# Last stage placed inside the experts' block, with paired statistics and an earlier first half of rows

**Trace summary.** How to read it: one execution, slowest core, us unless ns; L and a number is a source line. 1 busy time by engine, 2 the same in 40 slices (tenths; PEclk the granted TensorE clock), 3 DMA queues, 4 the chain that set the end, 5 groups by cost and what they waited for, 6 DMA issues and landing times. The chain is left out here.

```text
span 1173.8 us, 23343 instructions
## 1 busy us (share of the span) xinstructions
PE 953.1 (81%) x8707; PEld 767.7 (65%) x8739; DVE 830.2 (71%) x2082; ACT 534.5 (46%) x974; POOL 480.7 (41%) x405
## 2 busy tenths in 40 slices
PE   5999999999898889999999962501899999999900
PEld 4676667666676678777787751300688888889800
DVE  5688888888989689888888753377555665545326
ACT  4334334334576455666556544700344444444314
POOL 1112222211444255655665632102366667655234
PEclk9999999999999999999999985755899999999965
DMA  7100000000000000000000004601245445453155
GB/s 273 47 1 0 0 0 0 0 1 1 1 0 0 1 2 3 2 2 0 0 0 0 1 2 143 213 0 37 92 109 109 104 86 101 113 113 50 23 122 191
DMA packets 51870, 56.99 MB, mean 49 GB/s; under 512 B 11491, under 2 KB 43748, under 8 KB 51812
## 3 DMA queue, kind: packets, MB, share of 16 engines
q1 hardware_dynamic: 37938, 37.98, 9.8%
q0 software_dynamic: 12288, 17.05, 8.6%
q10 hardware_dynamic: 1586, 1.19, 0.3%
HBM read 35.09 MB, written 21.10 MB: 48 GB/s over the span
## 5 line engine op out<-in xcount | busy, mean ns | idle before, releaser
L148 POOL TENSOR_TENSOR ln_rstd<-ln_var,ln_mhalf 128x4 f32<-128x4 f32 x64 | 69.0, 1078 | 297.5 <-DVE ln_var L142 276.2
L1733 POOL DMA_INDIRECT acc_dram<-moe_o,moe_mine x64 | 107.4, 1678 | 111.6 <-ACT moe_o L1807 94.5
L1995 DVE TENSOR_TENSOR moe_h<-bank,moe_gate 128x512 f32<-128x512 f32 x64 | 44.2, 691 | 99.9 <-PE bank L87 99.9
L1724 POOL DMA_INDIRECT moe_got<-z_dram,moe_mine x64 | 71.5, 1118 | 89.6 <-DVE moe_mine L1960 70.4
L1106 POOL TENSOR_TENSOR hh_feat<-hh_ex,hh_rtot 128x1024 f32<-128x1024 f32 x32 | 61.9, 1935 | 107.6 <-DVE hh_rtot L1323 107.6
L85 PE MATMUL bank<-moe_rh,moe_wl 128*128 128x512 f32 x256 | 102.0, 398 | 1.5 <-issue 1.5
L86 PE MATMUL bank<-moe_rl,moe_wh 128*128 128x512 f32 x256 | 100.5, 393 | 0.0
L87 PE MATMUL bank<-moe_rh,moe_wh 128*128 128x512 f32 x256 | 100.4, 392 | 0.0
L1817 ACT ACTIVATE moe_gate<-bank 128x512 f32<-128x512 f32 x64 | 38.3, 598 | 84.9 <-PE bank L87 84.9
L85 PE MATMUL bank<-moe_wh,moe_hl 128*128 128x256 f32 x256 | 72.9, 285 | 0.0
L87 PE MATMUL bank<-moe_wh,moe_hh 128*128 128x256 f32 x256 | 72.4, 283 | 0.0
(11 more groups left out here) (290 smaller groups left out, 2970.7 us busy)
## 6 DMA issues: line engine op xcount, KB each, us to landing
moe_raw<-in_w SPq DMA_DIRECT2D x24, 512.0 KB, 4.9
x<-in_x SPq DMA_DIRECT2D x8, 512.0 KB, 12.5
z_dram<-moe_o SPq DMA_DIRECT2D x8, 512.0 KB, 3.3
acc_dram<-moe_zeros SPq DMA_DIRECT2D x8, 512.0 KB, 4.2
cl_y<-acc_dram SPq DMA_DIRECT2D x8, 512.0 KB, 4.6
out<-cl_y SPq DMA_DIRECT2D x8, 512.0 KB, 2.9
moe_got<-z_dram,moe_mine POOLq DMA_INDIRECT x64, 2.9
acc_dram<-moe_o,moe_mine POOLq DMA_INDIRECT x64, 3.8
```

The costliest lines, as they stand in the source:

```text
L148: pool.tensor_tensor(self.rstd[:, :], self.var[:, :], self.mhalf[:, :], ALU.pow).then_inc(rstd_ready, 1)
L1724: pool.indirect_dma_start(got[:, e % 2, j, :], None, s.z_dram, rows_of(e, j))\
L1733: pool.indirect_dma_start(s.acc_dram, rows_of(e, j), o[:, j, :], None, compute_op=ALU.add)\
L1995: nc.vector.tensor_tensor(h[:, q % 2, :], bank[4 + q % 2][:, :], gate[:, q % 2, :], ALU.mult)\
```

**Old kernel.**

| | us |
|---|---|
| median of 3 runs (1176.25 to 1180.27) | 1178.96 |
| profiled execution, its own time | 1175.64 |
| profiled execution, span | 1173.8 |
| TensorE busy in the span | 953.1 (81%) |
| VectorE busy | 830.2 (71%) |
| ScalarE busy | 534.5 (46%) |
| GpSimd busy | 480.7 (41%) |

**Reference program.**

```python
scores = softmax(xt @ wg)                                # xt: 4096 x 256, the normalised tokens
top_scores, sel = top_k(scores.T, 1024)                  # 1024 tokens for each of 8 experts
routed = xt[token_idx] * top_scores.reshape(-1, 1)
h = silu(routed @ w1[e]) * (routed @ w3[e])              # hidden 512
routed_out = h @ w2[e]
out = zeros_like(xt).at[token_idx].add(routed_out)       # sums over the experts
x = x + layernorm(out)                                   # the last stage
```

**Patch.** The function `close` and its block are gone. `close_layer` lays out the same stage after the experts' buffers have been released, and each engine's part of it is called at the end of that engine's part in the experts' block; SyncE starts it with a wait on the semaphore of the scatters. Batch 0 is loaded in four parts, and all loads are issued without waits between them. The statistics are taken for groups of batches, and the last batch is added and stored in two halves. In the last expert, the output rows of the first half are made after chunk q = 5, and copied ahead of the gate of q = 6, in place of after q = 7.

```diff
-    def whole_stats(self, nc, steps, var_ready, twice=False, minus=False):
+    def whole_stats(self, nc, steps, var_ready, twice=False, minus=False, n=TT):
+        st, dif, total, cv, sq, v, mean, var = (a[:, 0:n] for a in (
+            self.st, self.dif, self.sum, self.cv, self.sq, self.v, self.mean, self.var))
...
+def close_layer(nc, s, out, ctx, summed):
+    x = s.x
...
+    groups = [(0,), (1, 2), (3, 4), (5, 6), (7,)]
+    norms = [Norm(sb, f"_{n}", 2 * TT) for n in range(2)]
...
+    PARTS = [(b, 0, TT) for b in range(B - 1)] + [(B - 1, 0, TT // 2), (B - 1, TT // 2, TT)]
+
+    def sync(sp):
+        summed(sp)
+        for t in range(TT):
+            sp.dma_start(tiles(y, 0, t, t + 1), acc_rows[:, t, :]).then_inc(first_in[t], 16)
+        for b in range(1, B):
+            sp.dma_start(batch_of(y, b).rearrange("p (t c) -> p t c", t=TT), acc_rows[:, TT * b:TT * b + TT, :])\
+                .then_inc(y_in[b - 1], 16)
+        for n, (b, t0, t1) in enumerate(PARTS):
+            sp.wait_ge(x_ready, n + 1)
+            sp.dma_start(out_rows[:, TT * b + t0:TT * b + t1, :],
+                         tiles(y, b, t0, t1).rearrange("p (t c) -> p t c", c=D)).then_inc(x_out, 16)
+        sp.wait_ge(x_out, 16 * len(PARTS))
+
+    def scalar(act):
+        for n, g in enumerate(groups):
+            act.wait_ge(shift_ready, n + 1)
+            for b in g:
+                for t in range(TT):
+                    norms[n % 2].scaled(nc, tile_of(y, b, t), tile_of(y, b, t), place[b][1] + t).then_inc(normed, 1)
+
+    def gpsimd(pool):
+        for norm in norms:
+            pool.memset(norm.mhalf[:, :], -0.5).then_inc(fill, 1)
+        pool.wait_ge(fill, 2)
+        for n, g in enumerate(groups):
+            pool.wait_ge(var_ready, n + 1)
+            if n >= 2:
+                pool.wait_ge(normed, TT * (groups[n - 2][-1] + 1))
+            norms[n % 2].root_shift(pool, rstd_ready, n + 1, shift_ready, TT * len(g))
+
+    def vector(dve):
...
+        stats(0)
+        stats(1)
+        add(0)
+        stats(2)
+        add(1)
+        add(2)
+        stats(3)
+        add(3)
+        stats(4)
+        add(4)
+        add(5)
+        add(6)
+        for b, t0, t1 in PARTS[B - 1:]:
+            add(b, t0, t1)
...
+        space.close()
+        last_stage = close_layer(nc, s, out, ctx, lambda eng: eng.wait_ge(added, 16 * BLK * NE))
         block = ctx.enter_context(nc.Block())
...
             pool.wait_ge(added, ADDS * NE)
+            last_stage.gpsimd(pool)
...
             def body(e, par, i, first=False, listed=True, last=False):
                 for q in range(NH):
+                    if last and q == HC + 2:
+                        move_o(e, 0)
                     act.wait_ge(h1_done, NH * e + q + 1)
...
                 high(e, NH - 1)
-                move_o(e, 0)
                 if not last:
+                    move_o(e, 0)
                     for half in range(2):
                         move_rT(e + 1, half, bank)
                 move_o(e, 1)
...
-                pe.wait_ge(hl_ready, NH * e + HC)
-                out(e, par, 0)
+                    if last and q == HC + 1:
+                        pe.wait_ge(hl_ready, NH * e + HC)
+                        out(e, par, 0)
                 if not last:
+                    pe.wait_ge(hl_ready, NH * e + HC)
+                    out(e, par, 0)
                     pe.wait_ge(gate_ready, NH * e + NH)
...
-        moe(nc, s, w)
-        close(nc, s, w, out)
+        moe(nc, s, w, out)
```

More of the change, by code:

```diff
@@ L99, with __init__ @@
 class Norm:
-    def __init__(self, sb, tag=""):
+    def __init__(self, sb, tag="", TT=TT):
         sb = lambda n, shape, sb=sb: sb(n + tag, shape)
@@ L126, in tile_stats @@
         steps.did(nc.vector.bn_stats(self.st[:, t, :], tile))
-    def whole_stats(self, nc, steps, var_ready, twice=False, minus=False):
+    def whole_stats(self, nc, steps, var_ready, twice=False, minus=False, n=TT):
+        st, dif, total, cv, sq, v, mean, var = (a[:, 0:n] for a in (
+            self.st, self.dif, self.sum, self.cv, self.sq, self.v, self.mean, self.var))
         steps.settle()
-        steps.did(nc.vector.tensor_tensor(self.dif[:, :], self.st[:, :, 1], self.st[:, :, 4], ALU.subtract))
-        steps.did(nc.vector.tensor_tensor(self.sum[:, :], self.st[:, :, 1], self.st[:, :, 4], ALU.add))
-        steps.did(nc.vector.tensor_tensor(self.cv[:, :], self.st[:, :, 2], self.st[:, :, 5], ALU.add))
+        steps.did(nc.vector.tensor_tensor(dif, st[:, :, 1], st[:, :, 4], ALU.subtract))
+        steps.did(nc.vector.tensor_tensor(total, st[:, :, 1], st[:, :, 4], ALU.add))
+        steps.did(nc.vector.tensor_tensor(cv, st[:, :, 2], st[:, :, 5], ALU.add))
@@ L134, in whole_stats @@
         steps.settle()
-        steps.did(nc.vector.tensor_tensor(self.sq[:, :], self.dif[:, :], self.dif[:, :], ALU.mult))
-        steps.did(nc.vector.tensor_scalar(self.mean[:, :], self.sum[:, :], -0.5 if minus else 0.5, None, ALU.mult))
+        steps.did(nc.vector.tensor_tensor(sq, dif, dif, ALU.mult))
+        steps.did(nc.vector.tensor_scalar(mean, total, -0.5 if minus else 0.5, None, ALU.mult))
         steps.settle()
-        steps.did(nc.vector.scalar_tensor_tensor(out=self.v[:, :], in0=self.sq[:, :], scalar=D / 4.0,
-                                                 in1=self.cv[:, :], op0=ALU.mult, op1=ALU.add))
+        steps.did(nc.vector.scalar_tensor_tensor(out=v, in0=sq, scalar=D / 4.0, in1=cv, op0=ALU.mult, op1=ALU.add))
@@ L140, in whole_stats, with root @@
         steps.settle()
         a, e = (1 + EPS, EPS * EPS) if twice else (1.0, EPS)
-        nc.vector.tensor_scalar(self.var[:, :], self.v[:, :], a / D, e, ALU.mult, ALU.add).then_inc(var_ready, 1)
+        nc.vector.tensor_scalar(var, v, a / D, e, ALU.mult, ALU.add).then_inc(var_ready, 1)
     STATS_STEPS = TT + 6
[L146 to L152, removed]
+    def root(self, pool, rstd_ready, n=TT):
+        pool.tensor_tensor(self.rstd[:, 0:n], self.var[:, 0:n], self.mhalf[:, 0:n], ALU.pow).then_inc(rstd_ready, 1)
@@ L153, in root_shift @@
+    def root_shift(self, pool, rstd_ready, at, shift_ready, n=TT):
+        self.root(pool, rstd_ready, n)
         pool.wait_ge(rstd_ready, at)
-        pool.tensor_tensor(self.shift[:, :], self.mean[:, :], self.rstd[:, :], ALU.mult).then_inc(shift_ready, 1)
+        pool.tensor_tensor(self.shift[:, 0:n], self.mean[:, 0:n], self.rstd[:, 0:n], ALU.mult).then_inc(shift_ready, 1)
     def scaled(self, nc, out, in_, t):
@@ L1562, in hedgehog_layer, with stats, add @@
     return pr
+class CloseProgram:
+    pass
+def close_layer(nc, s, out, ctx, summed):
+    x = s.x
+    sb = lambda n, shape: ctx.enter_context(nc.sbuf_tensor("cl_" + n, shape, F32))
+    sem = lambda n: ctx.enter_context(nc.semaphore("cl_" + n))
+    y = sb("y", [P, B * TT * D])
+    groups = [(0,), (1, 2), (3, 4), (5, 6), (7,)]
+    norms = [Norm(sb, f"_{n}", 2 * TT) for n in range(2)]
+    place = {b: (n, i * TT) for n, g in enumerate(groups) for i, b in enumerate(g)}
+    first_in, y_in = [sem(f"first_in{t}") for t in range(TT)], [sem(f"y_in{b}") for b in range(1, B)]
+    fill, x_out, var_ready, rstd_ready, shift_ready, normed, x_ready = (
+        sem(n) for n in ("fill", "x_out", "var_ready", "rstd_ready", "shift_ready", "normed", "x_ready"))
+    acc_rows = s.acc_dram.rearrange("(g p) c -> p g c", p=P)
+    out_rows = out.rearrange("b (t p) c -> p (b t) c", p=P)
+    tiles = lambda v, b, t0, t1: v[:, (b * TT + t0) * D:(b * TT + t1) * D]
+    p = CloseProgram()
+    PARTS = [(b, 0, TT) for b in range(B - 1)] + [(B - 1, 0, TT // 2), (B - 1, TT // 2, TT)]
[27 more added lines that the diff above has]
+    def vector(dve):
+        steps = s.steps.on(dve)
+        def stats(n):
+            if n >= 2:
+                dve.wait_ge(shift_ready, n - 1)
+            else:
+                dve.wait_ge(fill, 2)
+            for b in groups[n]:
+                for t in range(TT):
+                    if b == 0:
+                        dve.wait_ge(first_in[t], 16)
+                    elif t == 0:
+                        dve.wait_ge(y_in[b - 1], 16)
+                    norms[n % 2].tile_stats(nc, steps, tile_of(y, b, t), place[b][1] + t)
+            norms[n % 2].whole_stats(nc, steps, var_ready, minus=True, n=TT * len(groups[n]))
+        def add(b, t0=0, t1=TT):
+            dve.wait_ge(normed, TT * b + t1)
+            nc.vector.tensor_tensor(tiles(y, b, t0, t1), tiles(y, b, t0, t1), tiles(x, b, t0, t1), ALU.add)\
+                .then_inc(x_ready, 1)
+        stats(0)
[12 more added lines that the diff above has]
+            add(b, t0, t1)
+    p.sync, p.scalar, p.gpsimd, p.vector = sync, scalar, gpsimd, vector
+    return p
@@ L1570, with moe @@
 W32 = CAP // 32
-def moe(nc, s, w):
+def moe(nc, s, w, out):
     x, norms, bank, ident = s.x, s.moe_norms, s.bank, s.ident
@@ L1584, in moe @@
     with ExitStack() as ctx:
-        sb = lambda n, shape, d=F32: ctx.enter_context(nc.sbuf_tensor("moe_" + n, shape, d))
```

(5 more changed lines are left out.)

**Outcome.** Run time went down by 0.85%.

The changed kernel takes 1167.17 us (median of 4 runs, 1166.72 to 1169.0) against 1178.3 us before (median of 4). The medians lie 11.1 us apart. The ratio is 0.9915 with a 95% interval of 0.9897 to 0.9934, which is 10.0 us of 1178.3 (7.8 to 12.1). The profiled execution took 1167.03 us with a span of 1165.2 us.

The account below looks back on a forecast made before the run. The change was taken to act on the tail behind the last expert's matmuls: scatters, block end, last stage. Terms -5.0 + 0.4 - 1.5 - 4 - 1 = -11.1 us took 1178.96 to 1168 us, range 1163.5 to 1172.5.

Parts of the forecast that it names:

- The common block: Between the last scatter's landing and the last stage's first load: one block in place of two removes about 5.0 us.
- Putting out the first half of rows sooner: Last expert: four scatters leave about 5.5 us earlier, but TensorE idles 2.1 us and the end comes about 0.4 us later.
- the second half sets the end: Last expert's scatters: the second half of rows decides the end, so sending the first half sooner should bring nothing.
- Pairing: Last stage's steady part: statistics for two batches at once save 1.3 us of each pair, about 4 us in all.
- GpSimd's root: Last stage: over eight columns it costs about twice its 1.0 us and still stalls during VectorE's additions.
- Quarters for the first load: Start of the last stage: loading 512 KB in quarters lets VectorE's statistics overlap its landing, saving about 1.5 us.
- The halved last addition and store: End of the last stage: halving the last addition and store gives about 1 us.
- The rival: TensorE's pause lowers its clock, adding 5.8 us; doubled roots use up pairing's saving; near 1180 us; chance of slower 0.03.

**Why the prediction came out right in its time, and which terms were off.**

The prediction was 1168 us; the kernel takes 1167.17. Its two main causes, the block's boundary and the pairing of batches, are shown. That the time fits to 1 us is in part luck: the end of the kernel gained 12.3 us, where the terms had 11.1, and about 2 us that the prediction did not have were lost some 270 us earlier.

- The common block, said to save 5.0 us: the gap between the last scatter's issue and the first load fell from 8.87 to 3.72 us, so 5.15 us. With the stage put back into a block of its own the gap was 8.86 us and the kernel took 5.6 us more; with the common block alone it took 4.6 us less than before by medians. This is one of the two main causes.
- Putting out the first half of rows sooner, said to cost 0.4 us because TensorE then idles while the last hidden chunk passes through ScalarE and VectorE: TensorE idled 2.17 us and the last scatter came 0.25 us later. With the old order of rows put back the 0.25 us were gone. The step that the second half sets the end holds for the changed kernel only. Before, GpSimd issued all eight scatters without a gap, 1.85 us apart, so the first half's start set the end; the sooner start freed GpSimd, and the pause used that up.
- Pairing, said to give 4 us, as 1.3 us for each pair: the total was too small and its working was off. With single batches the stage from the first load to the last addition took 37.04 us, with pairs 31.72, so 5.3 us. Half of it is work that VectorE no longer does (27.8 to 25.2 us busy: fewer sets of small dependent operations), half is waiting that went away (9.25 to 6.5 us idle). This is the other main cause. In the one steady interval of the trace a pair gains only 0.87 us (7.98 to 7.11). The rest goes with the order that pairs bring: the last batch's statistics start after four additions in place of six, 6.1 us sooner when counted from the first variance, and what follows them takes only 1.1 us longer. No run separates that order from the size of the groups. GpSimd's root was expected to double over eight columns and to stall beside additions. It takes 1.64 us over eight columns and 1.0 over four; beside an addition 2.54 and 1.91. The Trainium skill, SBUF — State Buffer, Who interferes with whom, says that a VectorE operation with two SBUF inputs contends with a GpSimd operation that reads SBUF, and that the ports which they share are locked to one of them at a time. The 0.9 us on top, next to an addition of 1.22 us, agree with it.
- Quarters for the first load, said to give 1.5 us: this step failed. The first variance did come 1.3 us sooner than with one load in the same kernel, but the two batches after it then waited for their data, and the stage took 31.72 us either way.
- The halved last addition and store, said to give 1 us: the addition ran 0.69 us in place of 1.22, but from its end to the end of the span it took 3.41 us, 3.30 before. The store's half was lost.
- Not foreseen: about 2 us are lost some 270 us ahead of the last expert. The third gather of the first expert takes 1.48 us in place of 0.95, its follower falls behind the next expert's weight loads, and the first product of the first expert comes 1.4 us later behind the first gather on average. It is why the traces show 12.3 us gained at the end and the runs only 10 to 11. That the longer gather causes the later start is read from eight traces of seven kernels, not isolated, and why it is longer stays open.
- The rival, said to end near 1180 us, was a lower TensorE clock after the new pause with nothing gained by pairing. Pairing gained, as told above. The lower clock came in one of four profiles with that pause: the granted clock fell to about 0.5 for 3 us and cost 1.5 us, not the 5.8 us that a whole half of rows at that clock would. The rival's own terms, 5.8 us more and none of the 4 us of pairing, add up to 1177.7 us.

So of the 12.3 us at the end, 5.15 are the block's boundary and 7.5 the stage, less 0.25 us at the last expert and 0.11 us at the last store. Of the stage's 7.5 us pairing brings 5.3. The rest is there with single batches too: 1.7 us because the first variance ends 5.4 us behind the first load in place of 7.1, and 0.5 us from the halved last addition. These shares depend on the order in which the parts are taken out: with pairs in place, giving up the quarters cost nothing.

**What to carry to other kernels.**

Look at what lies between the landing of the data that a stage waits for and the stage's first instruction: a boundary between blocks cost 5.1 us here, and with a wait on the semaphore in a common block the first load went out 3.7 us behind a scatter that takes 3.8 us to land. Where a chain of small dependent operations goes around three engines for each batch, taking two batches at once can pay twice, as it did here, in work and in waits. An earlier start of one item brings nothing where the next item's data arrive no sooner; follow the second one before counting the first one's gain.

**What the runs showed of the hardware.**

- GpSimd's power (the root of the variance) over 128x4 takes 1.01 to 1.04 us, over 128x8 1.64 us, so 0.6 us more for twice the columns. Started 0.17 us into an addition of VectorE's, it takes 1.91 and 2.54 us, so 0.9 us more at either size.
- A pause of 2.17 us in TensorE's work was followed by the lower clock level in one profile of four (0.53 over 3 us) and by none in three.
- Where a gather was issued 0.37 us behind three weight loads of 512 KB, in place of 0.23 us ahead of them, VectorE waited 6.62 us for the gathered rows in place of 4.31. Several gathers changed their times together there, so the cause is not isolated.
